# Attention and mixture-of-experts kernel on one core: the head's loads, the split of the first k and the first layer norm's statistics rearranged

## The chip, the cores and the metric

The kernel runs on 1 core of one Trainium2 chip. Its time is the device time of one execution in microseconds. A profiled execution, taken by the hardware profiler, gives the views that are read below; its own time stands beside its span, since the two are not the same.

## The reference, cut to what matters

```python
x = x + xattn(layernorm(x), ctx, Wq, bq, Wk, bk, Wv, bv, Wo, bo)   # 64 batches, 64 channels, T = 256, 8 heads of 8
x = x + ffn(layernorm(x), ...)                                     # 16 experts, top 2, and one shared expert
# layernorm(x) = (x - mean) / sqrt(var + 1e-5) over the last axis (256)
# xattn: q, k, v are projections of layernorm(x) and ctx over the channels; q and k get a rotary embedding;
#        softmax(q k^T / sqrt(8)) v, then a projection
```

The change touches the first layer norm and the making of q and k for the first batches. The experts are left as they are.

## The kernel before, in words

All 64 batches of x (64 channels by 256) lie in SBUF as 32 pairs: X is 128 partitions by 32 pairs by 256 columns. A pair is two batches, one on partitions 0 to 63, one on 64 to 127.

Every engine runs its own program: a prologue, and then one step for each number from -8 to 72. `at.has(n)` says that the engine has work for batch "step plus n". A batch passes through the steps in this order: its pair's q is projected in an even step six before the first of its batches, and its k in the odd step behind that (PE L1133). VectorE adds bias and rotates (L952, L954: rc and rs). GpSimd adds the two and splits the sum into three bf16 parts (L596, L599, L601, L602, L618). SyncE writes the parts to HBM one step later (L472, L474) and, three steps ahead of the batch's own, reads them back stacked as Q and K (L455); it first waits for the parts of q and of k to have landed. Two steps ahead the scores are computed once for their row maxima (PE L1118 into three banks, bank_s; VectorE L908 reduces each to M). GpSimd splits the maxima into Mb (L609, L612), TensorE transposes them (L1169), SyncE places them as two more rows of Q (L462). In the batch's own step the scores are computed again, shifted (L1146 into bank_st), ScalarE takes the exponential (L663), and TensorE sums the values (L1101). Later steps project, add to x, and take the second layer norm: VectorE L919, L922 and the guess of a root, GpSimd three Newton rounds (L583). In every eighth step from 12 on VectorE also ranks the experts of four tiles (L823 to L847, `route`): ten of these instructions fall in step 12, 20, 28, ..., and GpSimd scatters the rows in odd steps from 15 on (L558).

Within a step every engine goes through k = 0 to 7 in a fixed order, so an instruction waits for all those ahead of it on its engine. On SyncE the order is: loads of x and weights, the load of ctx for k (L381, two pairs ahead), that for v, the stacked Q and K, the rows of maxima, the parts.

The first layer norm of a pair is two instructions on VectorE, the statistics and their aggregation (`stats`, L766 and L769), a root on ScalarE (L645 for the first four pairs, L656 for the others), a reciprocal and a product on VectorE (`scales`, L774, L776), and the normalisation on ScalarE (L671) ahead of the projection of q. Before the change, x comes in eight loads of four pairs (512 KB each): the first opens SyncE's program, the other seven are issued together in step -7. VectorE takes the statistics of pairs 0 to 3 in its prologue, and the others at the ends of steps -6 to -3:

```python
stats(0, 4)
...
rest_of_pairs = {-6: (4, 6), -5: (6, 14), -4: (14, 23), -3: (23, NP)}
...
if at.i is None and at.r in rest_of_pairs:
    stats(*rest_of_pairs[at.r])
if at.i is None and at.r == 0:
    scales(4, NP)
```

## Time and profile before

| | us |
|---|---|
| median of 3 runs | 800.32 |
| lowest and highest of them | 799.45 and 800.66 |
| profiled execution, its own time | 804.65 |
| its span, first to last instruction | 802.8 |

The mean granted clock of TensorE over the span is 0.96. A row of the timeline is: start and duration in us, engine, line of the kernel, operation, what it writes and reads with shapes, and in brackets how long the engine had been idle and what ended that. PE is TensorE, PEld its weight load, DVE is VectorE, ACT ScalarE, POOL GpSimd, and SPq the issuing of transfers by SyncE. A row of the chain of waits has no bracket: each row is what the next one waited for.

### The profile page before, as it was taken

How to read it: one execution, taken by the hardware profiler on the slowest of the kernel's cores; microseconds unless marked ns; L12 is line 12 of the kernel's file. 1: busy time of each engine (PE TensorE's matmuls, PEld its weight loads, DVE VectorE, ACT ScalarE, POOL GpSimd, SP SyncE). 2: the span in 40 equal slices, each digit the busy share in tenths (PEclk: the TensorE clock that was granted, in tenths of full speed). 3: DMA queues.
4: the chain of work that ended last, by engine and by line, in shares of the span. 5: the costliest groups of instructions: out<-in, count | busy, mean ns of one | idle time of the engine just before them, and what ended most of it. 6: DMA issues, size and time to landing. Idle time of an engine off the chain costs nothing.

```text
span 802.8 us, 20301 instructions
## 1 busy us (share of the span) xinstructions
PE 712.5 (89%) x6072; PEld 510.3 (64%) x6073; DVE 600.6 (75%) x1657; ACT 468.7 (58%) x1087; POOL 472.7 (59%) x1071
## 2 busy tenths in 40 slices
PE   3589999999999999999999999999998899999800
PEld 2356666666566666666656666655797688888600
DVE  6978888988988888898898898876355244444467
ACT  4157777677677767767767776766522455555300
POOL 5455656587677767768767776743513265665600
PEclk9989999999999999999999999988999899999955
DMA  8576454445545445544544444440704455555289
GB/s 275 141 207 187 123 133 129 105 130 152 136 130 145 129 122 162 144 119 128 159 132 138 133 139 126 132 141 16 235 30 161 128 159 145 143 160 152 64 282 346
DMA packets 104537, 118.77 MB, mean 148 GB/s; under 512 B 14332, under 2 KB 91007, under 8 KB 104448
## 3 DMA queue, kind: packets, MB, share of 16 engines
q1 hardware_dynamic: 97536, 100.73, 45.5%
q0 software_dynamic: 6912, 16.93, 6.0%
q8 instruction: 48, 0.79, 0.4%
q14 instruction: 41, 0.34, 0.1%
HBM read 76.93 MB, written 42.24 MB: 148 GB/s over the span
## 4 chain that ended last, share of the span: by engine, by line
PE 69%; DVE 12%; POOL 6%; issue 5%; DMA 5%; SPq 2%; ACT 1%; POOLq 0%; DVEq 0%; ACTq 0%
PE bank_o L1101 12%; PE bank_s L1118 12%; PE bank_st L1146 11%; PE bank_st L1279 9%; PE bank_b L1133 6%; PE bank_s L1297 4%; DVE M L908 3%; DMA QK<-results 2%; PE bank_st L1241 2%; PE bank_b L1160 2%; DVE st L766 2%; POOL newton L583 1%; PE bank_a L1179 1%; PE bank_a L1169 1%; PE bank_a L1267 1%
## 5 line engine op out<-in xcount | busy, mean ns | idle before, releaser
L908 DVE TENSOR_REDUCE M<-bank_s 128x2 f32<-128x512 f32 x512 | 340.3, 684 | 57.5 <-PE bank_s L1118 54.9
L663 ACT ACTIVATE Pr<-bank_st 128x512 f32<-128x512 f32 x512 | 297.7, 598 | 132.3 <-PE bank_st L1146 119.8
L1118 PE MATMUL bank_s<-QK 72*128 72x256 bf16 x1024 | 199.8, 278 | 16.9 <-DMA QK<-parts 8.4
L1146 PE MATMUL bank_st<-QK 98*128 98x256 bf16 x1024 | 198.0, 275 | 2.0 <-ACT Pr L663 0.7
L1101 PE MATMUL bank_o<-Pr,wide 128*32 128x256 f32 x2048 | 139.8, 389 | 0.0
L1118 PEld LDWEIGHTS bank_s<-QK 72*128 72x128 bf16 x1024 | 91.1, 99 | 75.1 <-DVE M L908 43.7
L634 POOL DMA_INDIRECT results<-Pr,ids_out x80 | 78.8, 985 | 69.6 <-issue 46.4
L1146 PEld LDWEIGHTS bank_st<-QK 98*128 98x128 bf16 x1024 | 91.6, 98 | 39.5 <-ACT Pr L663 13.3
L596 POOL TENSOR_TENSOR work<-work 128x256 f32<-128x256 f32 x64 | 46.8, 731 | 88.2 <-DVE work L954 88.2
L1019 DVE TENSOR_TENSOR OT<-work,bank_st 128x128 f32<-128x128 f32 x80 | 23.0, 288 | 84.7 <-ACT work L746 84.7
L1279 PE MATMUL bank_st<-QK,xn 128*128 x320 | 84.6, 388 | 0.2 <-issue 0.2
L558 POOL DMA_INDIRECT slots<-ring,slot x64 | 63.5, 992 | 34.1 <-DVE slot L847 16.4
L1101 PEld LDWEIGHTS bank_o<-Pr,wide 128*32 128x32 f32 x2048 | 56.2, 110 | 35.2 <-issue 14.1
L1279 PEld LDWEIGHTS bank_st<-QK,xn 128*128 128x128 f32 x320 | 55.6, 194 | 5.3 <-issue 0.7
L1297 PE MATMUL bank_s<-wd,work 128*128 x160 | 48.2, 384 | 0.3 <-DVE Pr L1033 0.3
L599 POOL TENSOR_TENSOR parts_sb<-work 128x256 bf16<-128x256 f32 x64 | 46.5, 726 | 0.0
L601 POOL TENSOR_TENSOR work<-work,parts_sb 128x256 f32<-128x256 f32 x64 | 42.9, 671 | 5.0
L618 POOL TENSOR_TENSOR parts_sb<-work,parts_sb 128x256 bf16<-128x256 f32 x64 | 43.1, 673 | 0.3
L602 POOL TENSOR_TENSOR parts_sb<-work,parts_sb 128x256 bf16<-128x256 f32 x64 | 42.9, 671 | 0.0
L583 POOL TENSOR_TENSOR newton<-vv 128x1 f32<-128x1 f32 x96 | 18.7, 194 | 34.7 <-DVE vv L937 29.7
L1133 PE MATMUL bank_b<-ctx_kv,w 128*128 128x256 f32 x128 | 35.4, 400 | 4.2 <-DVE work L954 3.9
L1133 PE MATMUL bank_b<-xn,w 128*128 128x256 f32 x128 | 36.7, 413 | 2.2 <-ACT xn L671 2.2
(151 smaller groups left out, 1105.0 us busy)
## 6 DMA issues: line engine op xcount, KB each, us to landing
QK<-parts SPq DMA_DIRECT2D x128, 288.0 KB
parts<-parts_sb SPq DMA_DIRECT2D x128, 96.0 KB, 2.4
wide<-slots SPq DMA_DIRECT2D x80, 130.0 KB, 2.3
ctx_kv<-ctx_dram SPq DMA_DIRECT2D x64, 128.0 KB, 2.6
QK<-results SPq DMA_DIRECT2D x16, 512.0 KB, 8.2
X<-x_dram SPq DMA_DIRECT2D x8, 512.0 KB, 6.7
parts<-parts_sb SPq DMA_DIRECT2D x64, 64.0 KB, 2.1
QK<-w_gu SPq DMA_DIRECT2D x8, 512.0 KB, 8.3
```

What stands on the lines that cost most here:

```text
L558: pool.indirect_dma_start(out=slots, out_offset=bass.IndirectOffsetOnAxis(ap=slot[:, k, n:n + 1], axis=0), in_=ring[:, n % RING, :], in_of ...
L596: nc.gpsimd.tensor_tensor(qk[:, h], rc[:, h], rs[:, h], ALU.add).then_inc(s_qk, 1)
L599: nc.gpsimd.tensor_tensor(parts[:, p, h, 0, :], rc[:, h], rs[:, h], ALU.add).then_inc(s_p1, 1)
L634: pool.indirect_dma_start(out=results, out_offset=bass.IndirectOffsetOnAxis(ap=ids_out[:, at.mod(8, -4):at.mod(8, -4) + 1], axis=0), in_=y ...
L663: nc.scalar.activation(Pr[k][:], bank_st[k % 2][:], ACT.Exp, scale=SCALE).then_inc(s_exp, 1)
L908: nc.vector.tensor_reduce(M[:, c, 2 * ORDER[k]:2 * ORDER[k] + 2], bank_s[S_BANK[c][k]][:].rearrange("p (a s) -> p a s", a=2), AX.X, ALU.ma ...
L1101: last = nc.tensor.matmul(bank_o[32 * j:32 * j + 32, 0:T], Vcols[at.odd_pair(off)][:, first:first + 32], Pr[4 * group + j][:, T * chunk:T ...
L1118: last = nc.tensor.matmul(bank_s[S_BANK[at.mod(2)][k]][:, T * t:T * t + T], Q[c][0:KR, ORDER[k], P * t:P * t + P], K[c][0:KR, ORDER[k], :] ...
L1133: last = nc.tensor.matmul(bank_b[:, T * r:T * r + T], w[:, r if even else 2 + r, :], source[:, p, :], start=True, stop=True)
L1146: last = nc.tensor.matmul(bank_st[k % 2][:, T * s:T * s + T], K[c][0:MROW + 2, ORDER[k], P * s:P * s + P], Q[c][0:MROW + 2, ORDER[k], :], ...
L1279: last = nc.tensor.matmul(up_bank[m][:, 0:2 * I], xTs[m][:, c, :], weights(c), start=(c == 0), stop=(c == 1))
L1297: nc.tensor.matmul(down_bank[m][:, 0:T], aT[m][:, 0:P], weights, start=True, stop=True).then_inc(s_d, 1)
```

## The change

SyncE loads pair 0 of x alone (128 KB) and then, in place of one, the other three pairs of the first group in step -7; of the seven later groups two are issued in step -7 and one each in steps -2, 0, 2, 4 and 6. The tables `tab` come behind the weights, the identity in step -7 as well. In step -5 the k of pair 0 is projected into a bank of its own (bank_st[0]), so that TensorE need not wait for q to be read out of bank_b, and VectorE, not GpSimd, splits this k (`split`). VectorE takes the statistics of pair 0, then of pairs 1 to 7, in its prologue, those of pairs 8 to 11 at the ends of steps -6 and -5, and one pair each at the ends of the even steps 8 to 46. GpSimd takes the root as a power of -0.5, in eight groups: four small instructions in its prologue, in steps -5 and -4, and in steps 15, 23, 31, 39 and 47. ScalarE's two roots go. The identity's bf16 copy and the sum `beff` move from the prologues to step -4.

The constants and SyncE:

```diff
+        LN1 = (0, 1, 8, 12, 16, 20, 24, 28, 32)
+        ROPE_EARLY = -5
...
-            load_x(0)
+            sp.dma_start(X[:, 0, :], x[0:P, :]).then_inc(s_x0, 16)
             sp.dma_start(bias[:], bias6).then_inc(s_w, 16)
-            sp.dma_start(tab[:], rope).then_inc(s_w, 16)
-            sp.dma_start(ident[:], ident_in).then_inc(s_w, 16)
             sp.wait_ge(s_zero, 1)
             sp.dma_start(w[0:C, :, 0:C], w6).then_inc(s_wd, 16)
             sp.dma_start(w[C:P, :, C:P], w6).then_inc(s_wd, 16)
+            sp.dma_start(tab[:], rope).then_inc(s_w, 16)
...
                 if at.i is None and at.r == -7:
-                    for g in range(1, 8):
-                        load_x(g)
+                    sp.dma_start(ident[:], ident_in).then_inc(s_ident, 16)
+                    sp.dma_start(X[:, 1:4, :], x.rearrange("(n p) t -> p n t", p=P)[:, 1:4, :]).then_inc(s_x[0], 16)
+                    load_x(1)
+                    load_x(2)
+                if at.i is None and at.r % 2 == 0 and 0 <= at.r // 2 + 1 < 5:
+                    load_x(at.r // 2 + 4)
```

GpSimd:

```diff
+            def scales(n):
+                first, end = LN1[n:n + 2]
+                pool.wait_ge(s_mv1, end)
...
+                nc.gpsimd.tensor_tensor(var1[:, first:end], mv1[:, first:end, 1], eps[:].to_broadcast([P, end - first]),
+                                        ALU.add).then_inc(s_ln1, 1)
+                pool.wait_ge(s_ln1, 3 * n + 1)
+                nc.gpsimd.tensor_tensor(rstd1[:, first:end], var1[:, first:end], minus_half[:].to_broadcast([P, end - first]),
+                                        ALU.pow).then_inc(s_ln1, 1)
+                pool.wait_ge(s_ln1, 3 * n + 2)
+                nc.gpsimd.tensor_tensor(shift1[:, first:end], mv1[:, first:end, 0], rstd1[:, first:end],
+                                        ALU.mult).then_inc(s_ln1, 1)
+                pool.wait_ge(s_ln1, 3 * n + 3)
+                nc.gpsimd.tensor_tensor(shift1[:, first:end], newton[:, 2:3].to_broadcast([P, end - first]),
+                                        shift1[:, first:end], ALU.subtract).then_inc(s_rstd1, 1)
             for n, (piece, fill) in enumerate(pieces):
                 wait(pool, s_zero, n)
+                if n == 1:
+                    scales(0)
                 nc.gpsimd.memset(piece, fill).then_inc(s_zero, 1)
...
+                if at.r in (-5, -4):
+                    scales(at.r + 6)
+                if at.r % 8 == 7 and 3 <= (at.r + 9) // 8 < 8:
+                    scales((at.r + 9) // 8)
-                if at.has(6):
+                if at.has(6) and at.r != ROPE_EARLY:
```

ScalarE:

```diff
-            act.wait_ge(s_mv1, 4)
-            nc.scalar.activation(std1[:, 0:4], mv1[:, 0:4, 1], ACT.Sqrt, bias=eps[:, 0:1]).then_inc(s_std1, 1)
...
-                if at.i is None and at.r == -2:
-                    act.wait_ge(s_mv1, NP)
-                    nc.scalar.activation(std1[:, 4:NP], mv1[:, 4:NP, 1], ACT.Sqrt, bias=eps[:, 0:1]).then_inc(s_std1, 1)
...
-                        act.wait_ge(s_rstd1, 1 if at.i is None and pair < 4 else 2)
+                        act.wait_ge(s_rstd1, sum(first <= pair for first in LN1))
```

VectorE, where the three memsets of the pads have become pad(0), pad(1) and pad(2), the first two of them ahead of these lines:

```diff
-            stats(0, 4)
-            dve.wait_ge(s_w, 48)
-            nc.vector.tensor_copy(ident_b[:], ident[:]).then_inc(s_bo, 1)
-            scales(0, 4)
-            dve.wait_ge(s_bo, 2)
-            nc.vector.tensor_tensor(beff[:], bank_a[:, 0:1], bias[:, 4:5], ALU.add).then_inc(s_beff, 1)
+            stats(0, 1)
+            pad(2)
+            stats(1, 8)
+            dve.wait_ge(s_w, 32)
...
-            rest_of_pairs = {-6: (4, 6), -5: (6, 14), -4: (14, 23), -3: (23, NP)}
+            rest_of_pairs = {-6: (8, 10), -5: (10, 12)}
+            rest_of_pairs |= {8 * c - 16 + 2 * j: (4 * c + j, 4 * c + j + 1) for c in range(3, 8) for j in range(4)}
+
+            def split():
+                first, second, third = (parts[:, 0, 1, n, :] for n in range(3))
+                dve.wait_ge(s_rope, 2)
+                dve.wait_ge(s_qk, 1)
+                nc.vector.tensor_tensor(qk[:, 1], rc[:, 1], rs[:, 1], ALU.add).then_inc(s_qk, 1)
+                dve.wait_ge(s_p1, 1)
+                nc.vector.tensor_tensor(first, rc[:, 1], rs[:, 1], ALU.add).then_inc(s_p1, 1)
+                dve.wait_ge(s_p1, 2)
+                dve.wait_ge(s_qk, 2)
+                dve.wait_ge(s_r1, 1)
+                nc.vector.tensor_tensor(rest[:, 1], qk[:, 1], first, ALU.subtract).then_inc(s_r1, 1)
+                dve.wait_ge(s_p2, 1)
+                nc.vector.tensor_tensor(second, qk[:, 1], first, ALU.subtract).then_inc(s_p2, 1)
+                dve.wait_ge(s_p2, 2)
+                dve.wait_ge(s_r1, 2)
+                dve.wait_ge(s_pt, 1)
+                nc.vector.tensor_tensor(third, rest[:, 1], second, ALU.subtract).then_inc(s_pt, 1)
...
+                        source = bank_st[0] if at.r == ROPE_EARLY else bank_b
...
-                if at.i is None and at.r in rest_of_pairs:
+                if at.r == ROPE_EARLY:
+                    split()
+                if at.r in rest_of_pairs:
                     stats(*rest_of_pairs[at.r])
-                if at.i is None and at.r == 0:
-                    scales(4, NP)
+                if at.r == -4:
+                    dve.wait_ge(s_ident, 16)
+                    nc.vector.tensor_copy(ident_b[:], ident[:]).then_inc(s_bo, 1)
+                    dve.wait_ge(s_bo, 2)
+                    nc.vector.tensor_tensor(beff[:], bank_a[:, 0:1], bias[:, 4:5], ALU.add).then_inc(s_beff, 1)
```

TensorE:

```diff
+                if at.r == -4:
+                    pe.wait_ge(s_w, 32)
+                    nc.tensor.matmul(bank_a[:, 0:1], w[:, 5, :], bias[:, 5:6], start=True, stop=True).then_inc(s_bo, 1)
...
-                            held(at, bank_b, (s_x2, at.pairs(-3, add=1), NP))
+                            if at.r != ROPE_EARLY:
+                                held(at, bank_b, (s_x2, at.pairs(-3, add=1), NP))
+                        to = bank_st[0] if at.r == ROPE_EARLY else bank_b
```

## Rows read from the trace of the kernel before

**Rows 1.** The page: busy time, share of the span and instructions of each engine.

```profile
PE 712.5 (89%) x6072; PEld 510.3 (64%) x6073; DVE 600.6 (75%) x1657; ACT 468.7 (58%) x1087; POOL 472.7 (59%) x1071
```

**Rows 2.** The chain of waits, 0 to 45 us: start us, us, what.

```profile
14.42 0.66 DVE st L766 x2
...
29.79 0.58 DVE M L908
```

**Rows 3.** Timeline, 0 to 30 us: start us, us, engine, line, operation, [idle before].

```profile
10.44 0.48 DVE L952 SCALAR_TENSOR_TENSOR work<-bank_b,bias,tab 128x256 f32<-128x256 f32 x1 [2.79 <-PE bank_b L1133]
...
15.26 0.43 DVE L766 BATCH_NORM_STATS2 st<-X 128x6 f32<-128x256 f32 x1
...
15.80 0.43 DVE L766 BATCH_NORM_STATS2 st<-X 128x6 f32<-128x256 f32 x1
...
28.62 1.46 PE L1118 MATMUL bank_s<-QK 72*128 72x256 bf16 x6 [6.96 <-DMA QK<-parts]
```

**Rows 4.** Timeline of SyncE's queue, 0 to 62 us.

```profile
4.74 5.86 SPq L358 DMA_DIRECT2D X<-x_dram  x7
...
14.96 1.29 SPq L472 DMA_DIRECT2D parts<-parts_sb  x2
16.29 1.08 SPq L381 DMA_DIRECT2D ctx_kv<-ctx_dram  x2
18.45 0.58 SPq L472 DMA_DIRECT2D parts<-parts_sb  x1
```

**Rows 5.** DMA issues, 0 to 6 us: KB each, median us to landing.

```profile
X<-x_dram SPq DMA_DIRECT2D x4, 512.0 KB, 4.7
tab<-rope SPq DMA_DIRECT2D x1, 256.0 KB, 3.6
...
ctx_kv<-ctx_dram SPq DMA_DIRECT2D x1, 128.0 KB, 3.0
```

**Rows 6.** Chain of waits in step 0, the first layer norm's scales.

```profile
51.45 0.24 DVE rstd L774
```

**Rows 7.** Chain of waits from step 12 into step 13.

```profile
147.45 0.69 DVE M L908
...
148.19 0.39 PE bank_s L1118 x2
```

**Rows 8.** Timeline of VectorE from step 10 into step 11.

```profile
129.66 2.03 DVE L908 TENSOR_REDUCE M<-bank_s 128x2 f32<-128x512 f32 x3 [0.20 <-PE bank_s L1118]
...
132.63 0.69 DVE L908 TENSOR_REDUCE M<-bank_s 128x2 f32<-128x512 f32 x1 [0.56 <-PE bank_s L1118]
```

**Rows 9.** Timeline, step 12: a GpSimd and a VectorE instruction side by side.

```profile
144.00 0.73 POOL L599 TENSOR_TENSOR parts_sb<-work 128x256 bf16<-128x256 f32 x1
...
144.19 0.63 DVE L832 TENSOR_TENSOR route_sb<-cnt,ix 128x64 f32<-128x64 f32 x1
```

**Rows 10.** Timeline, steps 15 and 16: GpSimd, and TensorE's transpose of Mb.

```profile
168.44 0.97 POOL L558 DMA_INDIRECT slots<-ring,slot  x1 [0.30 <-issue]
...
170.24 0.74 POOL L596 TENSOR_TENSOR work<-work 128x256 f32<-128x256 f32 x1 [0.82 <-DVE work L954]
...
173.29 0.22 POOL L612 TENSOR_TENSOR Mb<-M,Mb 128x16 bf16<-128x16 f32 x1
...
173.80 0.23 PE L1169 MATMUL bank_a<-ident_b,Mb 128*32 128x128 bf16 x1
```

**Rows 11.** Groups by line, GpSimd: count, busy us, mean ns, idle before.

```profile
L583 POOL TENSOR_TENSOR newton<-newton 128x1 f32<-128x1 f32 x96 | 18.8, 195 | 7.5
```

**Rows 12.** Windows: us, busy of five engines, granted clock, DMA share, GB/s.

```profile
43.00:44.00 1.00, 0.33 (x2) 0.21 (x3) 0.88 (x2) 0.77 (x3) 0.92 (x4) 0.50 0.78 226
...
48.00:49.00 1.00, 1.00 (x6) 0.52 (x4) 0.84 (x2) 0.72 (x2) 0.95 (x2) 0.50 0.98 251
...
538.00:540.00 2.00, 2.00 (x20) 1.41 (x21) 0.86 (x4) 0.90 (x3) 0.92 (x5) 0.50 0.29 82
...
546.00:548.00 2.00, 2.00 (x16) 1.32 (x9) 0.41 (x1) 0.00 (x0) 0.00 (x0) 0.52 0.03 8
```

More of the change, by code:

```diff
@@ L613, in step @@
                                             ALU.subtract).then_inc(s_msp, 1)
-                if at.has(6):
+                if at.has(6) and at.r != ROPE_EARLY:
                     p, h = at.odd_pair(6), at.mod(2)
@@ L755, in _, with pad @@
             nc.vector.memset(newton[:, 2:3], 0.0)
-            for piece, fill in ((Qf[0][PAD:P], 0.0), (Kf[0][PAD:MROW], 0.0), (Kf[0][MROW:P], MINUS)):
-                nc.vector.memset(piece, fill).then_inc(s_pad, 1)
+            nc.vector.memset(minus_half[:], -0.5)
+            pads = ((Qf[0][PAD:P], 0.0), (Kf[0][PAD:MROW], 0.0), (Kf[0][MROW:P], MINUS))
+            def pad(n):
+                nc.vector.memset(*pads[n]).then_inc(s_pad, 1)
+            pad(0)
+            pad(1)
             def stats(first, end):
@@ L769, in stats @@
                         nc.vector.bn_aggr(mv1[:, p - 1, :], st1[:, (p - 1) % 2, :]).then_inc(s_mv1, 1)
-            def scales(first, end):
-                dve.wait_ge(s_std1, 1 if first == 0 else 2)
-                nc.vector.reciprocal(rstd1[:, first:end], std1[:, first:end]).then_inc(s_rc1, 1)
-                dve.wait_ge(s_rc1, 1 if first == 0 else 2)
-                nc.vector.scalar_tensor_tensor(shift1[:, first:end], mv1[:, first:end, 0], -1.0,
-                                               rstd1[:, first:end], ALU.mult, ALU.mult).then_inc(s_rstd1, 1)
-            stats(0, 4)
-            dve.wait_ge(s_w, 48)
-            nc.vector.tensor_copy(ident_b[:], ident[:]).then_inc(s_bo, 1)
-            scales(0, 4)
-            dve.wait_ge(s_bo, 2)
-            nc.vector.tensor_tensor(beff[:], bank_a[:, 0:1], bias[:, 4:5], ALU.add).then_inc(s_beff, 1)
+            stats(0, 1)
+            pad(2)
+            stats(1, 8)
+            dve.wait_ge(s_w, 32)
             done = [1 + ROUTE * (TT // GROUP)]
@@ L1068, in _ @@
             pe.wait_ge(s_wd, 32)
-            pe.wait_ge(s_w, 48)
-            nc.tensor.matmul(bank_a[:, 0:1], w[:, 5, :], bias[:, 5:6], start=True, stop=True).then_inc(s_bo, 1)
-            pe.wait_ge(s_beff, 1)
             def held(at, bank, main):
```

28 lines of the change are left out of this document (18 added, 10 removed).

## The prediction

> **What bounds the kernel now.** I began with the page: TensorE is busy for 89% of the span [rows 1], and in the attention nearly throughout, so what delays TensorE there lengthens the span and little else does. Then I asked the chain of waits for the head: from 14.42 us to 29.79 us it runs through VectorE's first-norm statistics, and behind them stands the first reduction of scores [rows 2]. The reader should not stop there, because the chain names only what ended last. The timeline shows who was nearly as late: the first scores could not start before 28.62 us, released by the landing of the stacked Q and K [rows 3]. So the statistics cost the head about 0.6 us more than this transfer does, not the 15 us that the chain seems to give them. Third, SyncE's queue: that transfer hangs on the parts of the first q and k, sent in one fixed order [rows 4]. Last I looked at where VectorE does hold TensorE in the attention: at the steps with ten routing instructions, 12, 20, 28 and so on [rows 7].
>
> **The change, part by part.** The prices come from one profiled execution, 804.65 us long with a span of 802.8 us. The median of the runs is 800.32 us, 4.33 us less. I work out differences and add them to either.
>
> The first q. Its rotation started at 10.44 us, when its projection was done [rows 3]. Pair 0 alone lands early and ScalarE, TensorE and GpSimd need little for it, but VectorE now has the statistics of pairs 1 to 7 ahead of step -6, and so ahead of this rotation. As many transfers stand ahead of the load of pairs 1 to 3 as stood ahead of the seven loads at 4.74 us [rows 4], so it is issued then. It holds 384 KB, between the tables' 256 KB with 3.6 us to landing and x's 512 KB with 4.7 us [rows 5]: 4.15 us, so it lands at 8.9. Seven statistics at a pitch of 15.80 - 15.26 = 0.54 us [rows 3] are 3.8 us; the rotation starts at 12.75, 2.3 us later than before. The ends: 3.0 us for 128 KB [rows 5] gives 11.6, 4.7 us gives 13.3. The projection is no limit: the tables, needed for the normalisation as well, are issued at about 3.2 us and land at about 6.8 by the same 3.6 us.
>
> The parts of q and k. q's parts were sent 14.96 - 10.44 = 4.52 us behind the start of its rotation, hence now at 17.25. On SyncE q's two transfers (1.29 us) and two ctx loads (1.08 us) stand ahead of k's [rows 4]; with the gaps this is 2.45 us, and k's parts leave at 19.7, where they left at 18.45. VectorE has them ready by then: from 12.75 two rotations (two instructions of 0.48 us each), two statistics (1.1 us) and five sums of 256 columns at about 0.43 us, the price of a statistic of as many [rows 3], end at about 17.9. So the second worker shortens the split by some 3 us, and the queue lets 1.25 us of it through, less than the rotation lost. Scores at 28.62 + 1.25 = 29.9; two matmuls of 0.24 us later the first reduction, 30.35 instead of 29.71 [rows 2, 3]: +0.65 us. Ends: -0.5 (load at 3.0 us) and +1.2 (at 4.7 us).
>
> A sum of two SBUF operands beside GpSimd is not free: in step 12 such an instruction, begun at 144.19 beside one of GpSimd that ended at 144.73, ended at 144.82 [rows 9], 0.09 us behind it. Five of the split's instructions could each wait out one of q's, at most 0.7 us. As q's own five take 4.5 us less the rotation's 1, k would be ready by about 19.3 at the latest, still ahead of the queue's 19.7. GpSimd in turn could wait 0.43 us for VectorE ahead of q's last part, and that would lie on the path: 0 to +0.43, of which I take nothing, as q is GpSimd's and mostly begun. The Trainium skill, SBUF — State Buffer, "Who interferes with whom", speaks against this part of the change: a VectorE instruction with two SBUF inputs contends with a GpSimd instruction that reads SBUF, and by the page's lock one fully blocks the other. The row agrees; by it the sum would be up to 0.4 us more than I take.
>
> The statistics and scales that leave the head. With 24 statistics less in steps -6 to -3 VectorE is idle before the first scores; that gives no more than what is in the +0.65 already, as the transfer is next late. At the end of step 0 the 28-pair reciprocal and product stood on the chain, 51.45 to 51.82 between two reductions [rows 6]: -0.37 us. ScalarE's root in step -2 lay beside other work: nothing.
>
> The 20 statistics in steps 8 to 46. In 15 of the steps they fall where VectorE waits for TensorE: 0.20 us before the first reductions of the odd step and 0.56 us before the next one [rows 8], 0.76 us for 0.55 us of work. I cost these at nothing; without that cover they would be 8 us. In five steps, 12, 20, 28, 36 and 44, VectorE is the bound: the reduction at 147.45, the first of step 13, has no idle time before it and TensorE's next scores, at 148.19, wait for it [rows 7]; the pattern is the same in all five. The statistic sits exactly ahead of that reduction: 5 x 0.55 = +2.75 us. Ends: 0 and +2.75.
>
> GpSimd's scales. In steps 15, 23, 31, 39 and 47 four instructions come behind the second scatter and ahead of the split and Mb, for which TensorE's transpose waits. One small instruction takes 0.195 us [rows 11], 0.27 us with its wait, so four take 1.08 us; they begin when the scatter ends at 169.41 and end at 170.5 to 170.8 (a 0.3 us gap may lie between), where the split began at 170.24. Mb was done at 173.51 and transposed at 173.80 [rows 10], 0.24 us of room after the signal. Exposed: 0 to 0.3 us, taken as 0.1, times five +0.5 us. No row shows a power on GpSimd: below it costs what the small product does, above what its dearest instruction does, 0.97 us [rows 10], which would add 0.8 us each. I take the small one, nearest in shape. In the prologue and in steps -5 and -4 either is covered: by the rotation's wait for x, and by SyncE's queue, where the stacked Q and K of batch 0 and pair 1's parts stand behind pair 0's. Without that cover three groups would be 3.2 us.
>
> Loads of x in steps -2, 0, 2, 4 and 6. Each stands ahead of ctx and of a stacked Q and K on SyncE's queue, with 5.86 / 7 = 0.84 us of issue [rows 4], and its 512 KB share the transfer engines. The scores that use the stacked load come a step later, so below the price is 0; above, one of the five coming late by that issue costs 0.84, say 1 us. I take +0.2 us, near the cover. The bf16 identity and the sum that go to step -4 lie in VectorE's idle time.
>
> The sum: 0.65 - 0.37 + 2.75 + 0.5 + 0.2 = **+3.7 us**: 808.4 us beside the profiled 804.65, and **804.0 us** beside the median.
>
> **The rivals.**
>
> Hidden statistics. VectorE could make up the 0.55 us in the routing steps as well, if something other than its own row of work sets 147.45. For: 15 other steps have room. Against: nothing idle ahead of that reduction. Then 3.7 - 2.75 = +1.0, 801.3 us: no change.
>
> TensorE's clock, the one that ends faster. Six windows from 43 to 49 us and five from 538 to 548 show a granted clock of 0.50, the 1.2 GHz level, with TensorE busy nearly throughout [rows 12]; at the start of the first it was little busy, 0.33 us of one. At 2.4 GHz half of the busy time would go: at most 2.8 us in the first and 5 us in the second. It decides if the rearranged head and queue keep TensorE busy where the clock falls. Against: nothing in the change shortens TensorE's wait for Mb ahead of the first stretch, and the second lies long behind all that is moved. Both gone: 3.7 - 7.8 = -4.1, 796.2 us, faster. The first alone gone: 801.2 us, no change.
>
> A slow power. At 0.8 us more in each of five steps the transposes wait: 3.7 + 4.0 = +7.7, 808.0 us.
>
> That the change doesn't do what it says is part of my forecast: the early pair does not start the head earlier, since the rotation stands behind seven other pairs.
>
> **How the numbers follow.** A measurement of this kernel tells about 0.2%, 1.6 us, from no change. Chances: the forecast 0.50, with a range of its own from 802.4 (head at its low end, GpSimd free) to 806.7 (head and loads at their upper ends, a power of 0.4 us); slow power 0.12; hidden statistics 0.15; first stretch of the clock alone 0.08; both stretches 0.15. Slower 0.50 + 0.12 = 0.62, same 0.15 + 0.08 = 0.23, faster 0.15. The range goes down to the hidden statistics with the head's low end and GpSimd's and the loads' terms at nothing, 799.4, less the 0.6 us by which the runs differ, 798.8; upward to the forecast's own end and the same 0.6, 807.3. It leaves out the two stretches of the clock and the upper part of the slow power.
>
> **What would show it.** Right: the first rotation (L952) at about 12.7 us with statistics right ahead of it; k's parts leaving at about 19.7; the first scores at about 29.9; in steps 12, 20, 28, 36 and 44 a statistic of x ahead of the first reduction of the odd step, and TensorE's wait there 0.5 us longer; in the other steps VectorE idle less and TensorE busy as before. Wrong: the rotation before 10.5 us (the loads land sooner than I took), scores before 27.5, a power above 0.5 us, or a window with clock 0.50 that is missing or new.

## The result, and the profile after

The changed kernel takes 810.49 us (median of ten runs, 807.8 to 814.1), the kernel before 799.75 in the ten runs beside it: a ratio of 1.0129, 95% interval 1.0103 to 1.0155. It is slower, as forecast, by 10.7 us instead of 3.7, and lies above the range. The profiled execution of the changed kernel took 809.88 us (span 807.7). That of the kernel before, 804.65, carries some 5 us that its median does not: in step 60 TensorE waits 1.44 us for a late transfer of stacked Q and K, and behind it stands the half-clock stretch from 538 to 548 us [rows 12]. The profile after has the same wait (1.37 us) and no such stretch. So the two profiles differ by 5 us in the end, but by 9 at step 52, and the second number is the one to explain.

The page's first line after, to be read beside [rows 1]: GpSimd has 27 instructions more and 10 us more of work, the other engines slightly less.

```profile
PE 708.2 (88%) x6072; PEld 507.3 (63%) x6073; DVE 599.4 (74%) x1659; ACT 467.5 (58%) x1084; POOL 482.7 (60%) x1098
```

The head in the timeline after:

```profile
4.27 0.58 POOL L549 TENSOR_TENSOR rstd<-var,minus_half 128x1 f32<-128x1 f32 x1
10.15 0.75 DVE L798 BATCH_NORM_STATS2 st<-X 128x6 f32<-128x256 f32 x2 [5.13 <-DMA X<-x_dram]
...
13.84 0.47 DVE L994 SCALAR_TENSOR_TENSOR work<-bank_b,bias,tab 128x256 f32<-128x256 f32 x1
...
16.36 0.85 DVE L922 TENSOR_TENSOR work<-work 128x256 f32<-128x256 f32 x1
...
18.57 1.29 SPq L480 DMA_DIRECT2D parts<-parts_sb  x2
...
21.03 0.58 SPq L480 DMA_DIRECT2D parts<-parts_sb  x1
...
21.79 2.08 PE L1188 MATMUL bank_b<-xn,w 128*128 128x256 f32 x4 [9.30 <-ACT xn L697]
...
30.45 1.77 PE L1171 MATMUL bank_s<-QK 72*128 72x256 bf16 x7 [3.48 <-DMA QK<-parts]
```

Pair 0 has its power at 4.27 us, but VectorE waits 5.13 us for pairs 1 to 7 and then works on them ahead of the first rotation, which starts at 13.84 (10.44 in [rows 3]). The pieces of q leave at 18.57 and those of k at 21.03 (14.96 and 18.45 in [rows 4]), the first scores at 30.45 (28.62). The first three of the five sums of VectorE's split, beside GpSimd's split of q, take 0.77 to 0.88 us each, the last two 0.41 and 0.42.

The timeline of step 15 after, to be read beside [rows 10]:

```profile
172.29 0.21 POOL L546 TENSOR_TENSOR var<-mv,eps 128x4 f32<-128x4 f32 x1
172.58 1.04 POOL L549 TENSOR_TENSOR rstd<-var,minus_half 128x4 f32<-128x4 f32 x1
173.70 0.21 POOL L552 TENSOR_TENSOR shift<-mv,rstd 128x4 f32<-128x4 f32 x1
...
174.13 0.73 POOL L628 TENSOR_TENSOR work<-work 128x256 f32<-128x256 f32 x1
...
177.44 0.23 PE L1224 MATMUL bank_a<-ident_b,Mb 128*32 128x128 bf16 x1 [0.80 <-POOL Mb L644]
```

The power of four columns takes 1.04 us, the three small operations around it 0.2 each. The split starts 1.84 us behind 172.29, Mb is late, and TensorE waits 0.80 us where it waited for nothing before.

A routing step in the timeline, to be read beside [rows 7]: the statistic stands right ahead of the reduction, and TensorE waits 1.46 us for it. Before the change it waited there as well, 0.92 us:

```profile
148.19 0.39 PE L1118 MATMUL bank_s<-QK 72*128 72x256 bf16 x2 [0.92 <-DVE M L908]
```

After:

```profile
149.87 0.42 DVE L798 BATCH_NORM_STATS2 st<-X 128x6 f32<-128x256 f32 x1
...
150.42 0.67 DVE L949 TENSOR_REDUCE M<-bank_s 128x2 f32<-128x512 f32 x1
...
151.15 0.39 PE L1171 MATMUL bank_s<-QK 72*128 72x256 bf16 x2 [1.46 <-DVE M L949]
```

TensorE transposes Mb once a step, so the start of that transpose, after less before, is the delay step by step. In us, with the same table for a second profile of the changed kernel (e12_again, below):

| place | predicted | first profile | second profile |
|---|---|---|---|
| head, to step 8 | +0.48 (0.65 - 0.37 + 0.2) | +2.24 | +3.79 |
| routing, steps 12 to 14, 20 to 22, 28 to 30, 36 to 38, 44 to 46 | +2.75 | +1.79 | +2.76 |
| scales, steps 15 to 16, 23 to 24, 31 to 32, 39 to 40, 47 to 48 | +0.5 | +3.68 | +3.63 |
| all other steps to 52 | 0 | +1.28 | +1.22 |
| sum at step 52 | +3.7 | +8.99 | +11.40 |

The row of the head hangs on the profile that is subtracted. The kernel of e9_five_more (below) is the kernel before up to step 12, and yet its transposes from step 1 on come 1.00 us later than in the profile before. In that profile TensorE runs the scores at the full clock around 42 us (0.39 us for two of these matmuls at 42.14 us), in e9_five_more at half of it (0.63 us for two at 43.03 us). So about 1 us of the head's figures lies between executions and not in the change.

### The profile page after: what moved, and what is told of

The parts are those of the page before. It is cut to its first block, busy times and chain, and to the rows that moved or that the text cites. A ratio compares the mean times of both kernels' runs of the same rounds, so it can differ in the third digit from the quotient of the medians.

```text
span 807.7 us, 20352 instructions
## 1 busy us (share of the span) xinstructions
PE 708.2 (88%) x6072; PEld 507.3 (63%) x6073; DVE 599.4 (74%) x1659; ACT 467.5 (58%) x1084; POOL 482.7 (60%) x1098
## 4 chain that ended last, share of the span: by engine, by line
PE 60%; DVE 11%; POOL 11%; issue 6%; DMA 5%; SPq 5%; ACT 1%; POOLq 0%; DVEq 0%; ACTq 0%
PE bank_o L1145 10%; PE bank_s L1171 10%; PE bank_st L1332 9%; PE bank_st L1201 9%; PE bank_b L1188 4%; PE bank_s L1350 4%; DVE M L949 4%; PE bank_st L1296 2%; DMA QK<-results 2%; DMA QK<-parts 1%; POOL newton L611 1%; POOL slots L586 1%; PE bank_b L1215 1%; DVE Pr L1103 1%; POOL work L628 1%
## 5 line engine op out<-in xcount | busy, mean ns | idle before, releaser
L1145 PE MATMUL bank_o<-Pr,wide 128*32 128x256 f32 x2048 | 137.8, 384 | 0.0
L719 ACT ACTIVATE O<-bank_o 128x256 f32<-128x256 f32 x64 | 24.6, 384 | 21.9 <-PE bank_o L1145 21.9
```

Source lines behind the costliest of these rows:

```text
L1145: last = nc.tensor.matmul(bank_o[32 * j:32 * j + 32, 0:T], Vcols[at.odd_pair(off)][:, first:first + 32], Pr[4 * group + j][:, T * chunk:T ...
```

## The experiments

All times are medians of runs interleaved with the kernel before (799.9 to 800.4 us there).

**The power alone (e1_no_root).** The late groups' power becomes a product; the root of pairs 12 to 31 is left out.

```diff
-                                        ALU.pow).then_inc(s_ln1, 1)
+                                        ALU.pow if n < 3 else ALU.mult).then_inc(s_ln1, 1)
```

> The power of the five late groups (pairs 12 to 31) becomes a product; what is left out is the root itself. Theory A (the power's own time on GpSimd is what steps 15, 23, 31, 39 and 47 lose): the group of four instructions falls from 1.84 us (172.29 to 174.13 in the changed kernel) to about 1.0 us, which the 0.82 us for which GpSimd waited there in the kernel before, and the 0.2 us of margin before the transpose, cover. The transposes of steps 16, 24, 32, 40 and 48 then lose 0 to 0.2 us each where they now lose 0.65 to 0.87, and the time falls by 2.8 to 3.7 us, to 806.8 to 807.7 us. Rival (any four dependent instructions ahead of the split cost this, or the loss is made elsewhere): a fall of at most 1 us, 809.5 us or more.

Measured: 808.9 us (806.81 to 812.83). The timeline of step 15 without the root:

```profile
172.15 0.21 POOL L546 TENSOR_TENSOR var<-mv,eps 128x4 f32<-128x4 f32 x1
172.44 0.20 POOL L549 TENSOR_TENSOR rstd<-var,minus_half 128x4 f32<-128x4 f32 x1
...
173.15 0.73 POOL L628 TENSOR_TENSOR work<-work 128x256 f32<-128x256 f32 x1
...
176.47 0.23 PE L1224 MATMUL bank_a<-ident_b,Mb 128*32 128x128 bf16 x1
```

The mechanism is theory A's: the group takes 1.00 us, the transpose waits for nothing, and steps 16, 24, 32, 40 and 48 lose 0.04 us at most. The time came down by 1.6 us only. The profiled execution, at 812.83 the longest run, shows where the rest went: its routing steps lost 0.34, 1.25, 1.36, 1.77 and 1.39 us. The windows around one of them (us, busy of five engines, granted clock, DMA share, GB/s):

```profile
285.00:286.00 1.00, 0.00 (x0) 0.00 (x0) 0.95 (x4) 0.20 (x1) 0.92 (x3) 1.00 0.62 135
286.00:287.00 1.00, 0.56 (x4) 0.37 (x4) 0.97 (x4) 0.00 (x0) 0.85 (x2) 0.80 0.80 279
287.00:288.00 1.00, 1.00 (x11) 0.51 (x13) 0.97 (x4) 0.61 (x2) 0.70 (x2) 0.50 0.75 226
...
290.00:291.00 1.00, 1.00 (x8) 0.87 (x6) 0.97 (x3) 0.60 (x1) 0.00 (x0) 0.99 0.62 124
```

TensorE stands still for 1.46 us here too, and this time its granted clock falls to 0.50, the 1.2 GHz level, for 3.4 us in which it is busy throughout. That happened at 218, 286, 354 and 423 us in this execution and in none of the routing steps of the changed kernel's first profile, behind the same wait. The fastest run, 806.81, lies at the edge of what theory A said for the root alone; what the clock did in it is not on record.

**No late work at all (e8_no_late).** The statistics and scales of pairs 12 to 31 are left out.

```diff
-            rest_of_pairs |= {8 * c - 16 + 2 * j: (4 * c + j, 4 * c + j + 1) for c in range(3, 8) for j in range(4)}
-                if at.r % 8 == 7 and 3 <= (at.r + 9) // 8 < 8:
-                    scales((at.r + 9) // 8)
-                                             ACT.Identity, scale=rstd1[:, bass.ds(pair, 1)],
+                                             ACT.Identity, scale=rstd1[:, bass.ds(pair % 12, 1)],
```

> The statistics and scales of pairs 12 to 31 are left out (pair p takes the scales of pair p mod 12), so that only the new head is left of the change. Theory A: of the 9.0 us that the transpose of step 59 comes later, 2.2 are made in the head and 6.8 between steps 8 and 52; without the late work the time is 799.75 + 2.2 = 802.0 us, up to 803.1 if the 1.1 us that the two profiled executions don't place belong to the head: 801.7 to 803.1 us. Rival (the head's delay goes on to cost later, by transfers that collide, or the head is most of the loss): 805 us or more.

Measured: 802.9 us, in theory A's range. The transposes are 2.73 us late at step 8 and 2.48 at step 52: nothing is lost between. So the new head costs about 3 us by the medians and the late work the other 7 to 8. TensorE's waits from 60 to 535 us (in total, times, longest) without the late work; for the same two lines the changed kernel, from 60 to 545, has 8.8 us in 7 waits and 3.7 in 6:

```profile
PE bank_s L1168 <- DVE M L946: 5.5, 6, 0.9
...
PE bank_a L1221 <- POOL Mb L642: 0.4, 1, 0.4
```

**The routing steps alone (e9_five_more).** Five statistics more in the kernel before.

```diff
+                if at.r in (12, 20, 28, 36, 44):
+                    n = (at.r - 12) // 8
+                    wait(dve, s_more, 2 * n)
+                    nc.vector.bn_stats(st1[:, n % 2, :], X[:, 14 + 4 * n, :]).then_inc(s_more, 1)
+                    dve.wait_ge(s_more, 2 * n + 1)
+                    nc.vector.bn_aggr(mv0[:, n, :], st1[:, n % 2, :]).then_inc(s_more, 1)
```

> The kernel before with five statistics more than it needs, one at the end of each of steps 12, 20, 28, 36 and 44. Theory A (each costs 0.3 us net as long as the clock stays at its full level, and some 1.0 us more where TensorE's longer wait is followed by a stretch at a granted clock of 0.50, as in four of the five steps of the run without the root): 5 x 0.3 = 1.5 us without such stretches, up to 5 x 1.3 = 6.5 with all of them: 801.3 to 806 us, and the runs of this kernel spread over 2 us or more, where those of the kernel before lie within 2. Rival (the prediction's price, 0.55 each and no more): 802.5 us in each run, with a spread below 1 us.

Measured: 803.59 us (802.69 to 805.32), 3.3 us above the kernel before. The rival's 802.5 us in each run is not what came, but the spread decides nothing: it is 2.6 us here, and 2.5 in the runs of the kernel before beside them, without their longest one. Each of the five steps is lengthened by 0.52 to 0.54 us, the prediction's 0.55, and the step behind gives 0.19 to 0.26 of it back in four of them. In step 38, behind the fourth, 0.65 more is lost, and the clock is at 0.50 there from about 350.7 to 354 us. That makes 2.3 us in the routing steps of this profile; the head's 1.00 is no part of the edit. The timeline of the fall; sixteen matmuls that take 1.08 us at the full clock take 1.99:

```profile
350.21 0.39 PE L1126 MATMUL bank_s<-QK 72*128 72x256 bf16 x2 [1.46 <-DVE M L910]
...
350.78 1.99 PE L1109 MATMUL bank_o<-Pr,wide 128*32 128x256 f32 x16
```

**Statistics out of the routing steps (e5_off_route).**

```diff
-            rest_of_pairs |= {8 * c - 16 + 2 * j: (4 * c + j, 4 * c + j + 1) for c in range(3, 8) for j in range(4)}
+            rest_of_pairs |= {8 * c - 16 + (0, 2, 3, 6)[j]: (4 * c + j, 4 * c + j + 1) for c in range(3, 8) for j in range(4)}
```

> The five statistics in steps 12, 20, 28, 36 and 44 move one step ahead, into the odd steps 11, 19, 27, 35 and 43. Theory A (a routing step has no room on VectorE, and an odd step has for one statistic of 0.55 us): the transposes of steps 13, 21, 29, 37 and 45 lose nothing where they now lose 0.34, 0.28, 0.29, 0.61 and 0.27 net, and the odd steps lose at most 0.1 each: 1.3 to 1.8 us off, and a little more where the wait of 1.46 us of TensorE in these steps is followed by a stretch at half clock: 807.5 to 809.2 us. Rival (a statistic ahead of an even step makes the guess for GpSimd's Newton steps late, and the pieces after it, as two statistics did in the odd steps 3 to 11 of the last run, 0.45 to 0.88 each): the loss moves to steps 13, 21, ... and the time stays at 810 to 811 us.

Measured: 807.02 us (806.95 to 808.18), 3.5 us below the changed kernel and just under theory A's range. The routing steps now lose 0.17 to 0.20 us each, TensorE waits 1.31 us in them, no window of this profile from 60 to 620 us has a lowered clock, and the five runs lie within 1.2 us. Of the 2.9 us between the two profiled executions 0.9 is made up to step 52 and some 1.4 is the late transfer of step 60, which this one does not have; that falls of the clock behind the longer waits add to this in the other runs of the changed kernel is argued, not shown.

**All late work early (e7_soon).** Pairs 12 to 31 two by two in steps 2 to 11, scales in the odd steps 5 to 13.

```diff
+            rest_of_pairs |= {r: (8 + 2 * r, 10 + 2 * r) for r in range(2, 12)}
+                if at.r in (5, 7, 9, 11, 13):
+                    scales((at.r + 1) // 2)
```

> The statistics of pairs 12 to 31 are taken two pairs a step in steps 2 to 11, ahead of every routing step, and the groups of scales in the odd steps 5 to 13, where GpSimd has no scatters to issue. Nothing is left out. Theory A (the late groups cost about 3.7 us because GpSimd has no room for 1.84 us in a step with scatters, and the statistics 1.8 us because they stand in routing steps): most of both comes back, less up to 0.3 us a step where two statistics (1.1 us) do not fit beside eight reductions: 805 to 808 us, with no loss at steps 15, 23, 31, 39 and 47. Rival 1 (any step loses what stands in it): the loss moves to steps 2 to 13 and the time stays at 810 to 811 us. Rival 2 (the loss is the head's): 810 us.

Measured: 806.35 us. From step 16 to step 52 nothing is lost, and steps 6, 8, 10, 12 and 14, right behind the groups of scales, lose nothing either, so the power does cost nothing in odd steps without scatters. But steps 2, 3, 5, 7, 9, 11 and 13 lose 0.63, 0.44, 0.79, 0.88, 0.81, 0.58 and 0.50 us: part of rival 1, because two statistics in every step do not fit where one in every second step does.

**The first rotation first (e3_q_first).** The statistics of pairs 1 to 7 stand behind it.

```diff
-            stats(1, 8)
-            rest_of_pairs = {-6: (8, 10), -5: (10, 12)}
+            rest_of_pairs = {-6: (1, 8), -5: (8, 12)}
```

> The statistics of pairs 1 to 7 stand behind the first rotation instead of ahead of it. Theory A (the head is late because VectorE waits 5.1 us for the second load of x and then works 3.7 us ahead of a rotation whose input is there at 10.4, and GpSimd and VectorE split side by side at 0.8 us an instruction): the first rotation is back at about 10.5 us (13.84 now), q's parts leave at about 15.5 (18.57), k's at 18 to 20 (21.03), the first scores run at 27.5 to 29.5 us (30.45) and the transpose of step 1 comes 0.8 to 2 us earlier; time 808.5 to 809.7 us. Rival (the second pair, whose scales still wait for the same seven statistics on GpSimd, or the queue that issues the transfers sets the pace from step -1 on): the first scores come earlier, but the transpose of step 1 stays within 0.4 us of 55.1, and the time stays at 810 to 811 us.

Measured: 806.66 us, 3.8 below the changed kernel and better than theory A's range. Its timeline:

```profile
10.49 0.48 DVE L993 SCALAR_TENSOR_TENSOR work<-bank_b,bias,tab 128x256 f32<-128x256 f32 x1 [5.47 <-PE bank_b L1187]
...
15.02 1.29 SPq L480 DMA_DIRECT2D parts<-parts_sb  x2
...
17.86 0.58 SPq L480 DMA_DIRECT2D parts<-parts_sb  x1
...
27.23 2.58 PE L1170 MATMUL bank_s<-QK 72*128 72x256 bf16 x10 [3.46 <-DMA QK<-parts]
```

The pieces of k leave 3.2 us earlier than in the changed kernel, the scores start 3.2 us earlier, and step 1 is 0.51 us ahead of the kernel before. The order of one block of statistics is most of what the head lost; by step 3 0.9 us is gone again to one late transfer of stacked Q and K. The fall of 3.8 us in the medians is more than the head's 3.0, so not all of it is placed.

**VectorE's split undone (e6_pool_split).** GpSimd splits the first k, as before.

```diff
-                if at.has(6) and at.r != ROPE_EARLY:
+                if at.has(6):
-                if at.r == ROPE_EARLY:
-                    split()
```

> The first k is split into its pieces by GpSimd, as in the kernel before; its own bank and all else stay as in the changed kernel. Theory A (side by side, the two engines' splits take 0.85 us an instruction where one alone takes 0.42 on VectorE, so that VectorE's split buys little): q's pieces are out 0.2 to 0.5 us earlier than at 18.57, k's about 1.5 us later than at 21.03 (GpSimd takes 3.4 us for them behind q's, and the scales of pairs 1 to 7, 2.5 us, come first): first scores at 31.5 to 33 us, step 1's transpose 0.5 to 1.5 us later, 811 to 812 us. Rival (VectorE's split costs as much as it gives, since GpSimd would be done with q's pieces 1 us earlier): 810 to 810.7 us.

Measured: 814.41 us, 3.9 above the changed kernel. Both theories had this part too small. Its timeline:

```profile
24.10 0.58 SPq L480 DMA_DIRECT2D parts<-parts_sb  x1
...
33.84 2.58 PE L1169 MATMUL bank_s<-QK 72*128 72x256 bf16 x10 [7.38 <-DMA QK<-parts]
```

The pieces of k leave 3.1 us later and the scores follow 3.4 later. So inside the changed head VectorE's split is worth 3 to 4 us, in spite of its slowed sums. That does not make it worth as much in itself: GpSimd, done with q's pieces at 18.27 us, first takes the scales of pairs 1 to 7, 2.3 us that the change has put there, and starts on k at 20.55. Without them k would have been ready that much earlier; no run splits k on GpSimd ahead of these scales.

**Loads of x, the table, pair 1's scales.** Three single edits of the changed kernel: all loads of x in step -7 (e4_loads_early), the first normalization not waiting for the table (e10_no_tab_wait), pair 1's scales in a group of their own (e11_own_pair).

```diff
+                    for g in range(2, 8):
+                        load_x(g)
...
+                        if at.r != -6:
+                            apart(act)
...
+        LN1 = (0, 1, 2, 8, 12, 16, 20, 24, 28, 32)
+                if at.r in (-5, -2, 1):
+                    scales((at.r + 8) // 3)
```

> All loads of x are issued in step -7, as in the kernel before, everything else as in the changed kernel. Theory A (the 1.0 us that the second batch's scores wait in step -1 comes from the loads of x ahead of its stack transfer): that wait is gone and the transposes of steps 1 to 8 come 0 to 0.5 us earlier; the DMA share of 10 to 20 us rises from 0.16 to 0.6 or more without making the parts later: 809.8 to 810.5 us. Rival (the loads are in the way of the pieces of q and k): the first scores come at 31.5 us or later (30.45 now) and the time rises to 811.5 us or more.

> The normalization of the first pair on ScalarE no longer waits for the rotation table; all else as in the changed kernel. Its wait of 6.49 us ends on that table's transfer although its scales are ready at 5.39, so theory A says: the function table's load moves up by about 1 us and the first normalization starts at 6.7 us (7.78 now), but the first rotation stays at 13.8 us, since the statistics of pairs 1 to 7 and not the projection set it: 810 to 811 us, no change. Rival (the projection sets the rotation): the first rotation comes up to 1 us earlier and with it the first scores, 809.5 us or less.

> The scales of pair 1 become a group of their own, those of pairs 2 to 7 follow in step -2 and those of pairs 8 to 11 in step 1; all else as in the changed kernel. Theory A (in the head the power's second price is that pair 1's normalization, 21.14 us, waits for seven pairs' scales, 2.55 us on GpSimd, and that the second q's split waits for the next group): pair 1's normalization comes 1.2 us earlier, at 19.9 us, its rotation at 22.7 (23.91), the transposes from step 1 on 0.5 to 1.5 us earlier; 808.5 to 810 us. Rival (the first pair alone sets the head): step 1's transpose within 0.3 us of 55.1, time 810 to 811 us.

Measured: 809.33, 810.78 and 812.16 us. The first lies among the changed kernel's own runs, with its scores at 31.08 us, so in this head the loads' places cost nothing that these runs tell, and the wait that theory A wanted gone stayed (step -1 is 2.03 us late, 1.69 in the first profile). The second is no change, as theory A said: the first projection starts at 6.16 us and the first rotation still at 13.57. The third fell against theory A: pair 1's projection starts at 20.78 us instead of 21.79, but the scores stay at 30.55 and step 1 is 3.53 us late, as it is in the second profile below (3.62); in both the clock is at 0.50 until about 53 us. Pair 1's scales are not what the first scores wait for; why this kernel is 1.7 us slower was not taken apart.

**A second profile (e12_again).** The changed kernel as it is.

> The changed kernel once more, for a second profile of it. Theory A: the transposes of steps 8 and 52 stand within 0.8 us of 109.6 and 480.7 us as long as no stretch at a granted clock of 0.50 falls between them, and 1 us later for each that follows a wait in a routing step; the time differs by as much from 809.88. Rival: the spread of its runs (807.8 to 814.1 us) has another place, the head or the end.

Measured: 810.53 us, one run, with the last column of the table. Scales and single statistics repeat within 0.1 us; head and routing do not. Step 8 is 1.55 us later than in the first profile, outside what theory A allowed without a stretch, and steps 36 to 38 lose 1.63 us where they lost 0.61. The windows of this profile:

```profile
20.00:30.00 10.00, 4.12 (x8) 2.35 (x8) 3.05 (x11) 1.09 (x2) 7.54 (x14) 0.50 0.57 136
30.00:40.00 10.00, 7.79 (x30) 4.66 (x30) 6.84 (x12) 0.38 (x1) 5.59 (x11) 0.50 0.71 192
40.00:50.00 10.00, 9.60 (x38) 5.82 (x37) 8.07 (x14) 3.17 (x7) 4.03 (x8) 0.50 0.80 225
...
357.00:359.00 2.00, 2.00 (x20) 0.83 (x18) 1.93 (x7) 0.74 (x2) 1.11 (x2) 0.50 0.33 97
```

The clock is at 0.50 from 20 to 50 us; the first profile has 0.50, 0.67 and 0.67 in the same three windows, and 1.00 in its routing steps. Where the clock differs, from 36 us on and in steps 36 to 38, stands a good part of what separates these two executions of the same kernel, but not all: the second load of x lands 0.5 us later in this one (statistics at 10.67 us, 10.15 in the first), and the first scores at 31.17 are already 0.7 behind 30.45 with the clock at 0.50 in both.

**Towards a version that keeps the useful parts (b3, b4, b5, b6).** All start from the first rotation first. b3_early loads x at once, takes eight late pairs in the head and twelve two by two in even steps; b4_spread spreads the loads and takes the twelve one by one; b5_spread_no_tab adds that the first normalization does not wait for the table; b6_own_pair adds pair 1's own group, with only its statistics ahead of the second rotation. The core of b4, and what b6 changes in it:

```diff
+            rest_of_pairs = {-6: (1, 8), -5: (8, 12), -4: (12, 15), -3: (15, 20)}
+            rest_of_pairs |= {r: (21 + r, 22 + r) for r in range(-1, 11)}
+                if at.r in (3, 5, 7, 9, 11):
+                    scales((at.r + 3) // 2)
...
+            rest_of_pairs = {-6: (1, 2), -5: (2, 6), -4: (6, 10), -3: (10, 18)}
+            rest_of_pairs |= {r: (20 + r, 21 + r) for r in range(-2, 12)}
```

> The changed kernel with the statistics of pairs 1 to 7 behind the first rotation, all loads of x in step -7, eight pairs' statistics in stretches where VectorE waits in the head (22 to 28 us), the other twelve two by two in the even steps 0 to 10, and the scales in the odd steps 3 to 11; nothing is left out. Theory A (the power costs nothing where GpSimd has no scatters, statistics cost nothing at the end of even steps without routing, and the head is as in the run with the first rotation ahead): transposes of steps 13 to 59 without a loss, step 1 at 0.5 us ahead of the kernel before, no more than 0.5 us lost on the way: 799.0 to 801.0 us. Rival (the statistics of the head push the second and third pair's rotations, or the loads their transfers): step 1 is 1.5 us or more late and the time 801.5 us or more.

> As the last run of the call before, with the loads of x spread (pairs 4 to 19 in step -7, the others in steps -4, -2 and 0) and twelve late statistics one by one in steps -1 to 10. Theory A (there two statistics together at the end of an even step cost 0.4 us each time, five times, and the loads of x in one row made the first scores 2.2 us later than with the first rotation ahead alone): the first scores come at 27.2 to 28 us, transposes 3 to 11 lose 0.1 to 0.2 us each where they lost 0.4, and the time is 800 to 802 us. Rival (the loads take their place from the pieces wherever they stand): first scores at 29 us or later, 802.5 us or more.

> The same with the first normalization not waiting for the rotation table. Now no statistics stand ahead of the first rotation, so theory A says that the projection sets it: the first rotation comes 0.7 to 1.1 us earlier than in the run beside it (10.5 us), q's pieces too, but k's pieces follow the second rotation, which waits for the statistics of pairs 1 to 7: the first scores come 0 to 0.5 us earlier, 799.7 to 802 us. Rival (the weights' transfer, not the normalization, is what the first projection waits for next): no change against the run beside it within 0.5 us.

> As the run without the wait for the table and with the late work spread (799.55 us), with the scales of pair 1 in a group of their own and only that pair's statistics between the first rotation and the second; pairs 2 to 17 follow in the stretches where VectorE waits, the last fourteen one by one in steps -2 to 11. Theory A (k's pieces then leave at about 14.5 us where they leave at 16.5, and pair 1's normalization no longer waits for seven pairs): first scores at 24.5 to 25.5 us (26.5), step 1 at 1 to 2 us earlier than there; 797 to 799 us, below the kernel before. Rival (the pieces of q and k split side by side again at 0.85 us an instruction, and the queue that issues the transfers sets the pace): first scores no earlier than 26 us, 799.3 us or more.

Measured: b3 804.15, b4 801.25, b5 799.55, b6 799.87 us. In b3 the rival held in the head (scores at 29.48 us, step 1 1.80 late), and a pair of statistics at the end of steps 2, 4, 6, 8 and 10 cost 0.37 to 0.45 us each time. b4's time is what theory A said, with the scores at 28.16 us, just behind its 28, and 0.12 to 0.44 us lost in steps 3, 5, 7, 9 and 11, more than its 0.1 to 0.2. To that point of the head b4 differs from b3 in the loads alone, so with the first rotation first the loads in one row do cost 1.3 us. b5 is level with the kernel before, ratio 0.9991 (0.9982 to 1.0001), and its timeline shows the early pair used at last:

```profile
8.33 0.48 DVE L995 SCALAR_TENSOR_TENSOR work<-bank_b,bias,tab 128x256 f32<-128x256 f32 x1 [3.31 <-PE bank_b L1189]
...
12.84 1.29 SPq L481 DMA_DIRECT2D parts<-parts_sb  x2
...
14.01 1.50 POOL L550 TENSOR_TENSOR rstd<-var,minus_half 128x7 f32<-128x7 f32 x1
...
14.44 0.42 DVE L923 TENSOR_TENSOR work<-work 128x256 f32<-128x256 f32 x1
...
15.59 0.46 POOL L553 TENSOR_TENSOR shift<-mv,rstd 128x7 f32<-128x7 f32 x1
...
16.48 0.58 SPq L481 DMA_DIRECT2D parts<-parts_sb  x1
...
26.52 2.58 PE L1172 MATMUL bank_s<-QK 72*128 72x256 bf16 x10 [4.12 <-DMA QK<-parts]
```

The rotation is 2.3 us ahead of b4's, more than theory A asked, and 2.1 ahead of [rows 3], the scores as much, and step 1 1.14 us ahead of the kernel before; steps 3 to 11 give that back, 0.1 to 0.45 us at a time, to the late statistics, and then nothing more is lost to step 52. b6 gained nothing on it: the pieces of k left at 15.93 us, but its stacked transfer was issued at 21.04 (20.59 in b5) and the scores ran at 27.01. That is the rival's place, the queue and the transfers; what holds that transfer back was not taken apart.

## Why the prediction was right in direction and wrong in size

**The step that failed most.** "No row shows a power on GpSimd ... I take the small one, nearest in shape." It costs 1.04 us for four columns, a little above the upper bound of 0.97 that the text had worked out, and the term of +0.5 us measured 3.7. The bound was nearly right and the choice between the ends wrong: a product of the same shape in the same place takes 0.20 (e1_no_root). The rival "slow power" had the mechanism, the five places and, at 0.8 us each, nearly the size (0.65 to 0.87 us measured). It lies 0.7 us above the range all the same, because it was given 0.12, and it is itself 2.5 us short, because the head was mis-sized as well. By its own terms the upper end of the forecast, 806.7, comes to 806.4, and the range would end as much lower; the result lies above either.

**The head.** Its order was right, its sizes were not. The rotation was put at 12.75 us and came at 13.84: the load of pairs 1 to 3 took 5.5 us from its issue at 4.62 to the statistics at 10.15, not 4.15, beyond the upper end of 4.7. The pieces of q came 4.73 us behind the rotation instead of 4.52, those of k 1.3 us later than forecast and the first scores 0.55 us. "0 to +0.43, of which I take nothing": the two splits ran side by side from 16.36 us on, one of q's sums took 0.85 us instead of 0.67, and the term measured 0.2. The term of +0.48 us (the reductions' 0.65, the roots' -0.37, the loads' 0.2) measured 2.24 and 3.79 in two profiles, of which some 1 us lies between executions, and 3.0 as a difference of medians (e8_no_late). Of these, the order of the statistics is shown by e3_q_first; that the loads of x cost little holds in this head by e4_loads_early; that pair 1's scales are covered holds for the first scores by e11_own_pair. The first reduction came at 31.07 us, 0.7 later than forecast; the other 1.0 us of the first profile was made behind it and was not taken apart.

**The routing steps.** Five statistics of 0.55 us on the path, and the rival of hidden statistics is refuted: each step lost 0.53 to 0.85 us in the first profile. Between 0.19 and 0.26 of it comes back in the next step, which the term left out, so +2.75 measured +1.79 without a fall of the clock. The 2.76 of the second profile is near it by chance: it holds one fall.

**The fifteen other statistics.** "I cost these at nothing" is nearly so for one at a time: nothing in five of the fifteen steps, 0.05 to 0.15 us in nine, 0.44 behind step 26 (not taken apart), 1.28 us in all with what else stands there. Two at a time do not fit, 0.4 us (b3_early).

**The clock.** The rival looked at the clock only as a gain, stretches that might vanish. The runs show it as a loss that follows the other terms: a wait of TensorE that costs 0.5 us by itself costs some 1.0 more when the clock falls behind it. In nine of the profiles a statistic stands in the routing steps and TensorE waits 1.46 to 1.77 us there: the clock fell behind 10 of these 45 waits, none in the changed kernel's first profile and four in e1_no_root. In the eight others, e5_off_route among them, these waits are 0.92 to 1.32 us, and it fell behind none of 40. How much of the 10.7 us this makes is not shown. The execution of the first profile, with no such fall, took 809.88 us all the same, 1.4 of it in step 60 for the late transfer that the second profile does not have. So the spread of the changed kernel's runs, 807.8 to 814.1 us, has at least three places: the head, these falls, and late transfers.

**The path of the change.** "The early pair does not start the head earlier, since the rotation stands behind seven other pairs" was right and is the core of the head's loss: e3_q_first and b5_spread_no_tab undo it, and step 1 is ahead of the kernel before, by 0.51 and 1.14 us.

## What to carry to other kernels

An operation that no row shows is priced at its dearer end when the place it goes to has no room: GpSimd had 0.8 us free in a step with scatters, and the group of four took 1.84; in a step without scatters the same group cost nothing. Loading one block alone gains nothing as long as one engine, in its program order, puts the work on later blocks ahead of what the early block feeds. Before moving work into "idle" time, ask what one unit, and what two, do there: one statistic at the end of every second step cost 0.15 us at most in nearly all of them, one at the end of every step 0.12 to 0.44 for two steps together, and two at once about 0.4.

## What the runs showed of the hardware

A power on GpSimd over 128 partitions took 0.58 us for one column, 1.04 for four and 1.50 to 1.57 for seven, about 0.4 us and 0.16 a column; sums and products of the same shapes took 0.19 to 0.22 where no sum of VectorE ran beside them.

VectorE's sums of two SBUF operands over 256 columns took 0.77 to 0.88 us beside GpSimd's split (the changed kernel, 16.36 to 18.8 us) and 0.42 beside GpSimd's power (14.44 us in the last timeline, inside the power's 14.01 to 15.51), while a seven-column product of GpSimd beside VectorE's split took 0.46. So in these timelines a split is in the way of a split, and the power is not in the way of one. The Trainium skill, SBUF — State Buffer, "Who interferes with whom", has such a VectorE instruction contend with a GpSimd instruction that reads SBUF; the split agrees with that (0.77 to 0.88 us), the power does not (0.42 us, no wait), and the measurement decides.

A wait of 1.46 us in which TensorE did nothing was followed in some executions by 3.4 us at a granted clock of 0.50, the 1.2 GHz level, with TensorE fully busy, and in others of the same kernel by none; over all profiles it was 10 of 45 such waits, and none of 40 waits of 0.92 to 1.32 us in the same place. The Trainium skill, TensorE: Matmul & The Clock Gate, Part 1, says of a kernel's start that the number of matmuls at the lower level differs from run to run. Two profiles of the changed kernel agree for the head (0.50 against 0.67 from 30 to 50 us), and show the same in the middle (0.50 against 1.00 from 357 to 359 us). At the start the granted clock has to be read beside the matmuls themselves: in e9_five_more it shows 1.00 from 36 to 50 us, while two matmuls of 256 columns take 0.63 us as they do at 0.50, where at the full clock they take 0.39.
